# Four groups in flight in the second network, with 512-column factor products

**Profiler page.** The page is one execution under the profiler, slowest core; times in us unless marked ns, Lnnn a source line. Parts: engine busy times, 40 slices in busy tenths (PEclk is TensorE's granted clock), DMA queues, the critical chain, the costliest instruction groups (busy, mean ns, idle before and its releaser), DMA issues.

```text
span 1748.0 us, 37398 instructions
## 1 busy us (share of the span) xinstructions
PE 1721.0 (98%) x11776; PEld 1709.8 (98%) x11776; DVE 1435.3 (82%) x3939; ACT 1023.0 (59%) x2158; POOL 734.9 (42%) x933
## 2 busy tenths in 40 slices
PE   7999999999999999999999999999999999999996
PEld 7999999999999999999999999999999999999996
DVE  6888888888888888888878888888888888888886
ACT  5565555556555655565655566656565655656564
POOL 4655566555656555668712221222212122211222
PEclk9999999999999999999999999999999999999998
DMA  5110111111111101121222101222011220212210
GB/s 203 44 59 30 60 48 60 42 32 58 51 57 53 49 30 60 51 97 43 72 64 64 61 29 45 66 63 66 24 50 61 66 63 24 66 45 66 63 42 19
DMA packets 82103, 98.16 MB, mean 56 GB/s; under 512 B 5152, under 2 KB 80416, under 8 KB 82080
## 3 DMA queue, kind: packets, MB, share of 16 engines
q1 hardware_dynamic: 82080, 97.87, 17.5%
HBM read 72.69 MB, written 25.17 MB: 56 GB/s over the span
## 4 chain that ended last, share of the span: by engine, by line
PE 96%; POOL 1%; ACT 1%; DVE 1%; issue 1%; DMA 1%; SPq 0%; ACTq 0%; DVEq 0%; POOLq 0%
PE n_ps_w L71 11%; PE n_ps_w L81 11%; PE n_ps_w L76 11%; PE n_ps_wh L71 8%; PE n_ps_wh L76 8%; PE n_ps_wh L1030 8%; PE n_ps_ctx L76 4%; PE n_ps_ctx L81 4%; PE n_ps_lin L76 4%; PE n_ps_lin L81 4%; PE n_ps_lin L71 4%; PE n_ps_ctx L71 4%; PE n_ps_u L1051 3%; PE n_ps_u L1052 3%; PE n_ps_u L357 3%; PE n_ps_u L1053 3%
## 5 line engine op out<-in xcount | busy, mean ns | idle before, releaser
L548 POOL TENSOR_TENSOR n_proj_lo<-n_proj,n_proj_hi 128x384 fp32r<-128x384 f32 x256 | 260.7, 1021 | 62.0 <-ACT n_proj_hi L471 61.8
L1215 POOL TENSOR_TENSOR n_c_sigma<-n_c_var,n_half 128x2 f32<-128x2 f32 x64 | 44.5, 695 | 566.3 <-DVE n_c_var L1317 566.3
L71 PE MATMUL n_ps_w<-n_w_hi,hT_halves 128*128 128x384 f32 x1152 | 271.6, 343 | 1.2 <-ACT n_ident_r L533 1.2
L81 PE MATMUL n_ps_w<-n_w_lo,hT_halves 128*128 128x384 f32 x1152 | 262.7, 335 | 0.0
L76 PE MATMUL n_ps_w<-n_w_hi,hT_halves 128*128 128x384 f32 x1152 | 262.6, 335 | 0.0
L471 ACT ACTIVATE n_proj_hi<-n_proj 128x384 fp32r<-128x384 f32 x256 | 133.0, 519 | 165.8 <-DVE n_proj L732 164.7
L732 DVE TENSOR_TENSOR n_proj<-n_ps_w,row 128x384 f32<-128x384 f32 x256 | 142.1, 555 | 83.4 <-PE n_ps_w L81 78.4
L76 PEld LDWEIGHTS n_ps_w<-n_w_hi,hT_halves 128*128 128x128 f32 x1152 | 206.1, 188 | 0.0
L81 PEld LDWEIGHTS n_ps_w<-n_w_lo,hT_halves 128*128 128x128 f32 x1152 | 206.0, 188 | 0.0
L71 PEld LDWEIGHTS n_ps_w<-n_w_hi,hT_halves 128*128 128x128 f32 x1152 | 194.9, 189 | 1.5 <-ACT n_ident_r L533 1.5
L1151 ACT ACTIVATE n_wh_hi<-n_ps_wh 128x512 fp32r<-128x512 f32 x192 | 113.4, 591 | 95.5 <-PE n_ps_wh L1030 95.2
(11 more groups left out here) (144 smaller groups left out, 4790.2 us busy)
## 6 DMA issues: line engine op xcount, KB each, us to landing
x_in<-x SPq DMA_DIRECT2D x64, 384.0 KB, 4.3
x_res<-x SPq DMA_DIRECT2D x64, 384.0 KB, 3.6
x<-x_out SPq DMA_DIRECT2D x32, 384.0 KB, 2.8
out<-x_out SPq DMA_DIRECT2D x32, 384.0 KB, 2.8
adj_in<-adj SPq DMA_DIRECT2D x64, 128.0 KB, 3.9
n_w_raw<-weights SPq DMA_DIRECT2D x9, 576.0 KB, 6.5
adjT<-adj_t SPq DMA_DIRECT2D x32, 128.0 KB, 2.5
row<-rows SPq DMA_DIRECT2D x12, 192.0 KB, 8.4
```

The costliest lines, as they stand in the source:

```text
L71: pe.matmul(out, a_hi, b_hi, start=(i == 0), stop=False)
L81: last = pe.matmul(out, a_hi, b_lo, start=False, stop=(i == len(pairs) - 1))
L548: pool.tensor_tensor(proj_lo[:, b, m], proj[:, b, m], proj_hi[:, b, m].bitcast(F32), ALU.subtract).then_inc(proj_lo_ready, 1)
```

**Old kernel.**

| | before |
|---|---|
| median of 3 runs | 1749.55 us (1749.09 to 1749.98) |
| profiled execution, time / span | 1749.79 us / 1748.0 us |
| TensorE busy (PE) | 1721.0 us, 98%, 11776 matmuls |
| VectorE busy (DVE) | 1435.3 us, 82% |
| ScalarE busy (ACT) | 1023.0 us, 59% |
| chain that ended last | PE 96% |
| granted TensorE clock | 0.997 |

**Computes.**

```python
x = x + network_one(relu(layernorm(x)), adj)
h = relu(layernorm(x))
for l in range(2):
    m_left = einsum('bsh,oh->bso', h, W_left[l]);  m_right = einsum('bsh,oh->bso', h, W_right[l])
    u_left = einsum('bih,bjh->bij', h, m_left) / sqrt(384);  u_right = the same with m_right
    u = u_left * triu(adj) + u_right * triu(adj, 1).T
    d = exp(u) * adj
    attention = d / (d.sum(axis=2, keepdims=True) + 1e-10)
    ctx = attention @ (h @ W_lin[l].T + b_lin[l])
    h = relu((ctx - mean) / (std + 1e-3) * ln_a[l] + ln_b[l])
x = x + h
```

**Modification.** Network two keeps four groups in flight. A pair is one layer of two groups. The factor product takes both groups of a pair in one matmul of 512 columns, and left and right sides are separate units, six to a pair, each of one PSUM bank. The buffers of h^T, of the transposed adjacency and of the masks are doubled in number. `scores` is moved: that of a pair's second group stands between the linear product and the context of the first, and waits until VectorE has masked the scores of the group before, since `ps_u` is one buffer. In the second layer h^T's high and low halves are no longer written in two pieces. The order on all five engines is new, and the loop runs 7 times over eight turns where it ran 15 times over four steps. Only the opening uses factor products of 256 columns still, for two of its units.

```diff
-        self.hT_halves = [sb(f"hT_halves{s}", [P, KT, G, 2, S], F32R) for s in range(STREAMS)]
+        self.hT_pair = sb("hT_pair", [P, 2, KT, G, 2, S], F32R)
+        self.hT_halves = [self.hT_pair[:, s] for s in range(STREAMS)]
...
-        wh_hi = sb("wh_hi", [P, KT, 2, GS], F32R)
+        wh_hi = sb("wh_hi", [P, KT, 2, 2 * GS], F32R)
...
-        ps_wh = ps("wh", [P, 2, 2, GS])
+        ps_wh = ps("wh", [P, 2, 2 * GS])
...
-            def factor(it, k, ht):
-                for m in range(2):
-                    pairs = [(w_hi[layer][:, m, ot, ht * P:(ht + 1) * P], w_lo[layer][:, m, ot, ht * P:(ht + 1) * P],
-                              hT_hi[s][:, ot], hT_lo[s][:, ot]) for ot in range(KT)]
-                    high_pass(pe, ps_wh[:, n % 2, m, :], pairs)
-                    low_high_pass(pe, ps_wh[:, n % 2, m, :], pairs)
...
+            def factor_pairs(pair, u):
+                layer, ht, m = pair % PAIRS // 2, u // 2, u % 2
+                return [(w_hi[layer][:, m, ot, ht * P:(ht + 1) * P], w_lo[layer][:, m, ot, ht * P:(ht + 1) * P],
+                         hT_pair[pair % 2][:, :, ot, :, 0, :], hT_pair[pair % 2][:, :, ot, :, 1, :]) for ot in range(KT)]
+            def factor(it, pair, u):
+                pe.wait_ge(wh_hi_ready, after_pair(it, pair, UNITS, u + 1))
+                pe.wait_ge(wh_lo_ready, after_pair(it, pair, UNITS, u + 1))
+                pe.wait_ge(hT_hi_ready, after_turn(it, 2 * pair + 1, 1, 1))
+                high_pass(pe, ps_wh[:, u % 2], factor_pairs(pair, u))
+                low_high_pass(pe, ps_wh[:, u % 2], factor_pairs(pair, u))
+                pe.wait_ge(hT_lo_ready, after_turn(it, 2 * pair + 1, 1, 1))
+                high_low_pass(pe, ps_wh[:, u % 2], factor_pairs(pair, u)).then_inc(wh_psum, 1)
...
-            def scores(it, k):
+            def scores(it, j, opening=False):
+                if not opening:
+                    pe.wait_ge(uT2_done, after_turn(it, j, 1, 0))
...
-            def step(it, k, final=False):
-                linear(it, k, 1)
-                factor(it, k + 1, 0)
-                for b in range(G):
-                    context(it, k, b)
-                for ht in range(1, KT):
-                    factor(it, k + 1, ht)
-                linear(it, k + 1, 0)
-                transpose_o(it, k + 2)
-                scores(it, k + 1)
+            def step(it, pair, final=False):
+                linear(it, j, 1)
+                scores(it, j + 1)
+                for b in range(G):
+                    context(it, j, b)
+                linear(it, j + 1, 0)
+                factor(it, pair + 1, 0)
+                linear(it, j + 1, 1)
+                factor(it, pair + 1, 1)
+                for b in range(G):
+                    context(it, j + 1, b)
+                factor(it, pair + 1, 2)
+                transpose_o(it, j + 4)
+                for u in range(3, UNITS):
+                    factor(it, pair + 1, u)
+                transpose_o(it, j + 5)
+                linear(it, j + 2, 0)
+                scores(it, j + 2)
...
             with pe.Fori(0, iters - 1) as it:
-                for k in (1, 2, 3, 4):
-                    step(it, k)
+                for pair in (1, 2, 3, 4):
+                    step(it, pair)
```

More of the change, by code:

```diff
@@ L87, in low_passes, with after_turn, after_pair, in_flight @@
     return high_low_pass(pe, out, pairs)
+FLIGHT = 4
+TURNS = FLIGHT * LAYERS
+PAIRS = TURNS // 2
+UNITS = 2 * KT
+def after_turn(it, j, per_turn, n):
+    return it * (TURNS * per_turn) + (j * per_turn + n)
+def after_pair(it, pair, per_pair, n):
+    return it * (PAIRS * per_pair) + (pair * per_pair + n)
+def in_flight(it, q, per_group, n):
+    return it * (FLIGHT * per_group) + (q * per_group + n)
+def loads_of(it, q):
+    return 16 * (FLIGHT // 2) * it + 16 * (q // 2 + 1)
+def flight_of(j):
+    return j // TURNS * FLIGHT + j % FLIGHT
 PROJECTIONS = [(0, LEFT), (0, RIGHT), (1, LEFT), (1, RIGHT), (0, SELF), (1, SELF)]
@@ L942, in load_adjT @@
[L942 to L956, removed]
@@ new lines, in load_adjT, with store_out, turn @@
+            def load_adjT(i, q):
+                sp.dma_start(adjT[q][:], group(adj_t_g, i, q)).then_inc(adjT_loaded[q], 16)
+            def store_out(i, q):
+                sp.wait_ge(sum_ready, in_flight(i, q, G, G))
+                sp.dma_start(group(out_g, i, q), x_out[q % 2][:]).then_inc(out_stored[q % 2], 16)
+            def turn(it, more):
+                sp.wait_ge(sides_done, in_flight(it, 2, 2, 2))
+                load_adj(it + 1, 0)
+                sp.wait_ge(sides_done, in_flight(it, 3, 2, 2))
+                load_adj(it + 1, 1)
+                sp.wait_ge(dT_ready, after_turn(it, 4, 1, 1))
+                load_adjT(it + 1, 0)
+                sp.wait_ge(dT_ready, after_turn(it, 5, 1, 1))
+                load_adjT(it + 1, 1)
+                sp.wait_ge(o_ready, after_turn(it, 8, 1, 1))
+                load_x(it + 1, 2)
+                sp.wait_ge(o_ready, after_turn(it, 9, 1, 1))
+                load_x(it + 1, 3)
+                store_out(it, 0)
+                load_res(it, 2)
+                sp.wait_ge(sides_done, in_flight(it, 4, 2, 2))
+                load_adj(it + 1, 2)
+                sp.wait_ge(dT_ready, after_turn(it, 6, 1, 1))
+                load_adjT(it + 1, 2)
+                sp.wait_ge(dT_ready, after_turn(it, 7, 1, 1))
+                load_adjT(it + 1, 3)
+                if more:
+                    sp.wait_ge(o_ready, after_turn(it, 10, 1, 1))
+                    load_x(it + 2, 0)
+                store_out(it, 1)
+                load_res(it, 3)
+                sp.wait_ge(sides_done, in_flight(it, 5, 2, 2))
+                load_adj(it + 1, 3)
+                if more:
+                    sp.wait_ge(o_ready, after_turn(it, 11, 1, 1))
+                    load_x(it + 2, 1)
+                store_out(it, 2)
+                load_res(it + 1, 0)
+                store_out(it, 3)
+                load_res(it + 1, 1)
@@ new lines, in sync @@
+            for q in range(FLIGHT):
+                load_adjT(0, q)
+            for t in range(2):
+                sp.wait_ge(first.x_loaded[t], 16 * (ones + 1))
+                sp.sem_inc(x_loaded[t], 16)
+                sp.wait_ge(first.o_ready, after(ones - 1, 4 + t, 1, 1))
+                sp.wait_ge(shared.x1_stored[t], 48)
+                load_x(0, 2 + t)
+                sp.wait_ge(first.adj_loaded[t], 16 * (ones + 1))
+                sp.sem_inc(adj_loaded[t], 16)
+            sp.wait_ge(first.x1_ready, after_group(ones - 1, 0, G, G))
@@ L958, in sync @@
             sp.dma_start(x_g[x_g.shape[0] - 2], x_out[0][:]).then_inc(shared.x1_stored[0], 16)
             load_res(0, 0)
+            sp.wait_ge(sides_done, 2)
+            load_adj(0, 2)
+            for t in range(2):
+                sp.wait_ge(o_ready, 2 + t + 1)
+                load_x(1, t)
+            sp.wait_ge(sides_done, 4)
+            load_adj(0, 3)
             sp.wait_ge(last_summed, G)
@@ L993, in sync @@
[L993 to L997, removed]
-        def tensor(pe):
[L1000 to L1006, removed]
+            for t in range(2):
+                sp.wait_ge(shared.x1_stored[t], 16 * (ones + 1))
+                sp.sem_inc(out_stored[t], 16)
@@ new lines, in sync, with transpose_o @@
+            with sp.Fori(0, iters - 2) as it:
+                turn(it, True)
+            turn(iters - 2, False)
+            for q in range(FLIGHT):
+                store_out(iters - 1, q)
+                if q < 2:
+                    load_res(iters - 1, q + 2)
+            for t in range(2):
+                sp.wait_ge(out_stored[t], 16 * (iters * FLIGHT // 2 + 1))
+        def tensor(pe):
+            def transpose_o(it, j):
+                o = x_o if j % TURNS < FLIGHT else ctx_o[j % 2]
+                pe.wait_ge(hT_lo_ready, after_turn(it, j, 1, 0))
+                pe.wait_ge(o_ready, after_turn(it, j, 1, 1))
@@ new lines, in first_factor, with linear @@
+            def first_factor(u, g):
+                pairs = [(a_hi, a_lo, b_hi[:, g], b_lo[:, g])
+                         for a_hi, a_lo, b_hi, b_lo in factor_pairs(0, u)]
+                out = ps_wh[:, u % 2, g * GS:(g + 1) * GS]
+                pe.wait_ge(hT_hi_ready, g + 1)
+                high_pass(pe, out, pairs)
+                low_high_pass(pe, out, pairs)
+                pe.wait_ge(hT_lo_ready, g + 1)
+                return high_low_pass(pe, out, pairs)
+            def linear(it, j, b):
+                q, layer = j % FLIGHT, j % TURNS // FLIGHT
+                pe.wait_ge(lin_out, after_turn(it, j, G, b + 1))
+                pairs = [(hT_hi[q][:, kt, b], hT_lo[q][:, kt, b],
@@ L1062, in context @@
                 low_high_pass(pe, ps_ctx[:, b, 0:D + 2], pairs)
-                pe.wait_ge(lin_lo_ready[b], after(it, k, 1, 1))
+                pe.wait_ge(lin_lo_ready[b], after_turn(it, j, 1, 1))
                 high_low_pass(pe, ps_ctx[:, b, 0:D + 2], pairs).then_inc(ctx_psum, 1)
```

(229 more changed lines are left out.)

397 lines of the change are left out of this document (169 added, 228 removed).

**Forecast.** The prediction took TensorE's stream to bound the kernel: 1749.6 us less 18 for merged matmul starts, plus 2 for waits, less 1 for opening and tail, about 1732 us. Range: 1727 to 1745 us in 8 of 10 cases.

**Effect.** The kernel now needs 1.2% more time.

The changed kernel takes 1769.89 us (median of 5 runs, 1768.39 to 1770.56), the kernel before 1749.35 us in the same series: 1.0115 times as long, 95% interval 1.0104 to 1.0127. It is 20 us slower where 18 us less were forecast. The profiled execution has a span of 1767.7 us at a granted clock of 0.996.

What follows compares the result with a forecast made beforehand.

Steps and rivals of the forecast that it cites:

- TensorE sets the time where the change acts: From 1300 to 1500 us TensorE is busy for all 200 us at full clock, VectorE for 163.75 us.
- Two starts of 256 columns cost 239.4 ns, one of 512 costs 229 ns, so 18 us are saved: Factor product: 3456 matmuls become some 1728, each saving about 10 ns; 18 us gained in all.
- The 2 us allowed for waits on VectorE: Loss of 2 us allowed for TensorE's new waits, from the order of VectorE's work and the mask before second scores.
- the scores' single buffer: A pair's second scores wait for the first's mask, one linear product of 1.57 us between; within 2 us allowed.
- the work between the subtractions: After a pair's second context VectorE has other work between subtractions of units 2, 3, 4; within 2 us allowed.
- a time of 1756 us, with 26 us for VectorE falling behind once in a pair: Strongest opposing case: TensorE waits 0.8 us in each of 32 pairs, 26 us in all; no chance of its own.
- 0.07 to any slower outcome: Whole kernel: chance 0.07 for slower by over 0.2%, against 0.89 faster and 0.04 within 0.2%.
- VectorE's load of 82%: VectorE's load, where the change acts, stays at about 82% or falls slightly.
- The opening and tail, 1 us less: Opening and tail, where TensorE is busy for 34 of 48 us, put at 1 us less.

**Why the prediction was wrong.**

**The main cause of the outcome** is that the new order and the doubled loop make TensorE wait for VectorE at three kinds of places in every eight turns (a turn is one layer of one group of two graphs). With the waits taken away together (a low half made earlier, VectorE's loop edge moved, GpSimd's residual work cut to 2 of 384 columns) the kernel took 1742.05 us instead of 1769.89 us, 28 us less, and 0.43% under the kernel before. TensorE's last matmul ended 23 us earlier; 4.4 us of the 28 us come from a shorter chain behind it. Counted from the traces, the new waits cost some 31 us (4.2 us more than before in eight turns, 7.5 times over the loop), while the loop as a whole got 18 us longer (7.5 times 2.4 us): some 13 us were saved in it, about 12 of them by the distances of the merged matmuls. The other 2 us of the 20 us lie outside the loop. The three edits take back 23 of the 31 us; most of the rest are waits at factor units that stayed (1.9 us in eight turns, against 1.0 us before).

- **TensorE sets the time where the change acts**: right for the kernel before, 200 of 200 us busy. The failure was to carry this over. A saturated engine shows no slack of its own, but it says nothing of how close the others are behind it under a new order. Its idle time rose to 5.4 us in 200.
- **Two starts of 256 columns cost 239.4 ns, one of 512 costs 229 ns, so 18 us are saved**: right in kind, too large in size. The wide matmul came every 232 ns, and 119.5 ns was the distance over the whole old loop, so the gain is 7 ns for each two, 12 us in all. With narrow matmuls in the new order the distance was 118.3 ns, which leaves 5 ns and 8 us. A difference of 10 ns taken from two distances of over 100 ns carries their whole error.
- **The 2 us allowed for waits on VectorE were the step that failed.** It should have been some 31 us. The prediction named two of the places (the scores' single buffer, the work between the subtractions) and even a time of 1756 us, with 26 us for VectorE falling behind once in a pair, but gave 0.07 to any slower outcome. It took VectorE's load of 82% for slack, and it didn't price any wait from the durations in the rows. The work in front of one low half, a residual of 1.02 us and statistics of 1.6 us, was there to be added up against the 3 us that TensorE has from the end of that linear product to the pass that needs it. Moving the statistics behind it alone saved 6.7 us.
- **That a loop over twice the steps costs the same** was taken without a word. VectorE's body grew from 171 to 344 records, and from each jump back to the next instruction it then took 2.7 to 3.0 us instead of about 0.25 us. Moving the loop's edge saved 8.1 us, and only shifting the code by 100 instructions 6.2 us.
- **GpSimd was left out** as an engine at 42% of the span. Its additions, two of 1.0 us in a row, stretch VectorE's operations beside them from 0.42 to 1.24 us. With its work cut to 2 of 384 columns the kernel took 1755.87 us, 14 us less, of which 4.4 us lie behind TensorE's last matmul. The kernel before had the same stretch (its addition took 1.05 us once in four steps), but at most 0.1 us of it reached TensorE at a time; in the new order two or three operations are hit in eight turns, with TensorE waiting close behind. The Trainium skill, "SBUF — State Buffer", section "Who interferes with whom", says that a VectorE instruction with two inputs in SBUF contends with a GpSimd one that reads SBUF, and calls the port pair that they share an exclusive lock. The trace agrees: the addition begun at 1302.21 us ends 0.3 us after GpSimd's second one, which ends at 1303.15 us.
- **The opening and tail, 1 us less**: wrong in sign, of little weight. Outside the loops the time grew by about 2 us (1748.0 less 15 passes of 54.0 us before; 1767.7 less 7 passes of 110.4 us and half of one after); 1.7 us of it stand behind TensorE's last matmul (12.7 us before, 14.4 us after). The reason was not traced.

What is not settled: the price of the merge by itself. With two narrow matmuls in the new order the kernel took 1778.86 us, 9 us more, but that run also has a gap of about 1.7 us at TensorE's own loop edge that the changed kernel hasn't, and no wait for the mask there. The 8 to 12 us rest on distances in the traces. In the run with all three edits TensorE's last matmul ended 5 us before that of the kernel before, with some waits left in it.

**What to carry to other kernels.**

When one engine is full and a change gives it a new order, add up for each thing it waits for what the producing engine has queued in front of it, from row durations, and compare with the time that the full engine has until then; an average load of 80% hides waits of 1 us that recur in each pass. Put what the full engine needs next in front of statistics and residuals, and keep two-input VectorE operations that it waits for away from long GpSimd ones. After enlarging a loop, look for a gap without a releaser behind its branch and for a rise in instruction packets; the place of the edge and a shift of the code are cheap things to try.

**What the runs showed of the hardware.**

- **A loop's code is fetched anew or not, depending on where it lies.** VectorE's body of 344 records cost 2.7 to 3.0 us between branch and next instruction, with some five 8 KB packets in a pass; with 345 records but the edge elsewhere, or with the same body 100 instructions further on, it cost 0.15 to 0.24 us with none of these packets. TensorE's body of 707 records shows no such gap; with 947 records it had one of 1.5 to 2.0 us, and 16 KB packets rose from 15 to 73.
- **The cost of a matmul start beyond its columns is small here.** At full clock 256 columns came every 117.5 to 119.5 ns, 384 every 174 ns and 512 every 227 to 233 ns, each with its own weight load. By an estimate of one column in each cycle of the granted clock, 2.4 GHz, the columns alone are 106.7, 160 and 213.3 ns, so 11 to 20 ns are left, and they don't shrink with width. The Trainium skill, "TensorE: Matmul & The Clock Gate", section "Back-to-back issue gap", gives N columns at 2.4 GHz plus 2.5 ns for an isolated matmul, 216 ns for 512; the trace has 11 to 17 ns more.
- **A long GpSimd operation holds up a VectorE one beside it.** VectorE's additions and masks of 128x256 with two inputs in SBUF usually took 0.42 us. Beside GpSimd's 128x384 additions they took 1.23 to 1.27 us in the changed kernel, 18 times between 950 us and the end, and each of the 18 ended 0.28 us after a GpSimd addition did.
- **Waits on different causes added up**: 6.7, 8.1 and 14.0 us singly, 27.8 us together.
